# Products of probabilities and values in three batches per head, behind a ring of six places

**Profiler page.** The page is one execution under the profiler, slowest core; times in us unless marked ns, Lnnn a source line. Parts: engine busy times, 40 slices in busy tenths (PEclk is TensorE's granted clock), DMA queues, the critical chain, the costliest instruction groups (busy, mean ns, idle before and its releaser), DMA issues.

```text
span 184.0 us, 3737 instructions; the slowest of 8 cores (180.4 to 184.0 us)
## 1 busy us (share of the span) xinstructions
PE 166.4 (90%) x1355; PEld 108.6 (59%) x1355; DVE 111.4 (61%) x268; ACT 95.5 (52%) x204; POOL 67.8 (37%) x114
## 2 busy tenths in 40 slices
PE   6369999979979699999999999799699999999993
PEld 5258695745633334444444433343599999999991
DVE  1397238686597496996998569029607555555121
ACT  3259513622584568686867756673734433343211
POOL 8991056014751011340512082440002666664400
PEclk9999999988999999999999999999889999999998
DMA  6899101476816460073829503726003430000003
GB/s 147 228 331 321 32 0 53 149 147 166 195 46 157 106 200 0 3 216 144 271 80 276 170 0 111 212 86 220 9 0 114 115 74 0 4 0 0 4 0 114
DMA packets 11711, 20.70 MB, mean 113 GB/s; under 512 B 2557, under 2 KB 5117, under 8 KB 11565
## 3 DMA queue, kind: packets, MB, share of 16 engines
q1 hardware_dynamic: 11504, 20.42, 38.4%
q10 hardware_dynamic: 189, 0.04, 0.1%
HBM read 18.32 MB, written 2.10 MB: 111 GB/s over the span
## 4 chain that ended last, share of the span: by engine, by line
PE 74%; issue 6%; DMA 6%; DVE 4%; POOL 4%; ACT 4%; SPq 1%; DVEq 0%; POOLq 0%
PE banks L1339 18%; PE banks L1210 9%; PE banks L1233 8%; PE banks L1351 8%; PE banks L1183 7%; PE banks L1104 5%; PE banks L1133 4%; DMA x_in<-in_x_keys 4%; PE banks L1076 3%; DMA q_stack<-neg_max_t 2%; PE banks L1250 2%; PE banks L1092 2%; PE banks L1083 2%; PE banks L1213 1%; ACT probs L694 1%
## 5 line engine op out<-in xcount | busy, mean ns | idle before, releaser
L913 DVE CUSTOM_DVE_ANT_0 masked<-banks,mask 128x1024 bf16<-128x1024 f32 (+3 forms) x64 | 46.3, 753 | 14.7 <-PE banks L1183 14.2
L694 ACT ACTIVATE probs<-banks 128x512 f32<-128x512 f32 (+3 forms) x88 | 42.4, 524 | 21.2 <-PE banks L1213 17.3
L1210 PE MATMUL banks<-q_stack,k_stack 115*128 115x512 bf16 (+1 forms) x96 | 30.3, 332 | 1.5 <-DMA q_stack<-neg_max_t 1.5
L1183 PE MATMUL banks<-k_stack,q_stack 112*128 112x512 bf16 (+1 forms) x96 | 24.9, 328 | 2.8 <-DVE maxima L913 2.1
L1339 PE MATMUL banks<-xn_hi,up_hi 128*128 128x256 f32 (+1 forms) x88 | 25.5, 290 | 0.1
L1339 PE MATMUL banks<-xn_lo,up_hi 128*128 128x256 f32 (+1 forms) x88 | 25.4, 288 | 0.0
L1339 PE MATMUL banks<-xn_hi,up_lo 128*128 128x256 f32 (+1 forms) x88 | 25.3, 288 | 0.0
L1233 PE MATMUL banks<-probs,v_all 128*32 128x256 f32 (+7 forms) x448 | 23.9, 297 | 0.0
L563 POOL CAST wd_hi<-wd_raw 128x512 fp32r<-128x512 f32 (+1 forms) x8 | 9.7, 1209 | 27.5 <-PE banks L1351 27.5
L1210 PEld LDWEIGHTS banks<-q_stack,k_stack 115*128 115x128 bf16 x96 | 9.2, 96 | 17.8 <-ACT probs L694 6.6
L565 POOL TENSOR_TENSOR wd_lo<-wd_raw,wd_hi 128x512 fp32r<-128x512 f32 (+1 forms) x11 | 15.6, 1419 | 9.7 <-ACT wd_hi L731 9.1
(11 more groups left out here) (135 smaller groups left out, 290.2 us busy)
## 6 DMA issues: line engine op xcount, KB each, us to landing
up_raw<-in_wgu_t SPq DMA_DIRECT2D x10, 512.0 KB, 6.0
wd_raw<-in_wd_t SPq DMA_DIRECT2D x10, 256.0 KB, 3.6
x_in<-in_x_keys SPq DMA_DIRECT2D x8, 256.0 KB, 7.1
q_rows<-q_rows_dram SPq DMA_DIRECT2D x8, 192.0 KB, 3.7
k_stack<-k_rows_dram SPq DMA_DIRECT2D x6, 192.0 KB, 4.0
w_in<-in_wqkv_t SPq DMA_DIRECT2D x1, 1024.0 KB, 12.5
wo_in<-in_wo_t SPq DMA_DIRECT2D x4, 256.0 KB, 3.0
k_rows_dram<-k_parts SPq DMA_DIRECT2D x2, 384.0 KB, 3.6
```

The lines of the kernel that those rows point to most:

```text
L694: act.activation(probs[:, (NS * n + j) % PRING, at:at + cols], ring_ps[i % ERING][:, 0:cols], ACT.Exp, scale=SCALE).then_inc(ring_read, 1)
L913: dve.tensor_tensor_reduce(masked[:, i % MRING, 0:w], max_ps[:, b0:b0 + w], mask[:, SEQ - w:], 1.0, NEG, ALU.add, ALU.max, maxima[:, n % 2 ...
L1183: mm = pe.matmul(max_ps[:, b0 + k0:b0 + k1], q_stack[s][0:STACK, g * GCOLS:(g + 1) * GCOLS], k_stack[0:STACK, n, k0:k1], start=True, stop= ...
L1210: mm = pe.matmul(ring_ps[i % ERING][:, at:at + cols], k_stack[0:STACKM, n, t * P:(t + 1) * P], q_stack[s][0:STACKM, q0:q0 + cols], start=T ...
```

**Starting point.**

| what | value |
|---|---|
| time, median of 3 runs | 186.53 us (185.79 to 187.24) |
| profiled execution, its time | 185.88 us |
| span of its slowest core | 184.0 us (others from 180.4) |
| TensorE (PE) busy | 166.4 us, 90% |
| VectorE (DVE) busy | 111.4 us, 61% |
| ScalarE (ACT) busy | 95.5 us, 52% |
| GpSimd (POOL) busy | 67.8 us, 37% |
| chain that ended last, PE's share | 74% |
| value products, busy time on PE outside the last head | 23.9 us, 448 records |
| PE's wait at head 1's first scores for the landing of the maxima | 1.46 us |
| PE's wait in head 7 for the joined values, ahead of a projection at 117.02 | 1.22 us |

**Reference program.**

```python
x = x + attention(layernorm(x), Wq, Wk, Wv, Wo)
x = x + (silu(ln(x) @ w_gate.T) * (ln(x) @ w_up.T)) @ w_down.T
# attention, for each key/value head n and its 4 query heads:
logits = q @ k.T * scale          # q, k after rotary embedding
logits = where(causal, logits, lowest)
out    = softmax(logits) @ v      # then out @ Wo.T
```

**Modification.** The value products of a head were issued one step at a time: step 0 after unit 5, step 1 after unit 7, steps 2, 3 and 4 after units 8, 9 and 10, steps 5 and 6 after units 0 and 1 of the next head. They are now issued in three batches: steps 0 and 1 after unit 7, steps 2 and 3 after unit 9, steps 4, 5 and 6 after unit 1 of the next head. In the last head, steps 4 to 6 come behind the last unit. The ring of probabilities has six places instead of four. The products, their operands and their number are the same; the tables that use the last two places of the ring at the start move with them.

```diff
-PRING = 4
+PRING = 6
...
+        VALUES_TIMES = {LAST_UNIT[3]: [(0, 0), (0, 1)], LAST_UNIT[5]: [(0, 2), (0, 3)], 1: [(1, 4), (1, 5), (1, 6)]}
...
-                    j = UNITS[e][0]
-                    if e == LAST_UNIT[j] and j >= 2:
-                        times_values(n, j - 2)
-                    if e < 2 and n >= 1:
-                        times_values(n - 1, NS - 2 + e)
+                    for behind, j in VALUES_TIMES.get(e, []):
+                        if n >= behind:
+                            times_values(n - behind, j)
...
-            times_values(NKV - 1, NS - 2)
-            times_values(NKV - 1, NS - 1)
+            for j in range(4, NS):
+                times_values(NKV - 1, j)
```

**Effect.** Change in run time: -1.6%.

The median went from 186.66 us (4 runs of the kernel before) to 183.78 us (4 runs, 183.30 to 184.53), a ratio of 0.9841 with a 95% interval of 0.9808 to 0.9874. That is 2.9 us less, faster by 1.6%.

A forecast was written before the change was run, and what follows sets the result against it. TensorE was taken to set the pace mid-attention, busy 8.31 of 8.31 us per head. Savings of 1.8 + 0.7 + 0.4 + 0.5 = 3.4 us gave a forecast of 183.2 us, range 181.2 to 185.6.

The forecast's parts named there:

- fixed price on TensorE: Value products in every head: each batch saved gives about 0.24 us, four per head 0.95 us.
- The deeper ring: Ring of probabilities: it adds no instruction, so it has no term in the sum.
- Not all of the 0.95 us reaches the end: Ahead of the scores of g=5: a 0.3 us wait for the mask of g=7, leaving 0.6 us in heads 1, 3, 5.
- ScalarE's ring of score banks: Ahead of the scores of g=5: ScalarE's ring is near its limit where the 0.3 us wait is expected.
- Heads 2 and 4: VectorE has 7.93 us of work in 8.32 there, so no more than 0.35 us comes out.
- Head 0: It waits 1.46 us for the landing of its maxima and gives nothing.
- Heads 5 to 7: Head 5 gives 0.6 us, head 6 0.4 us ahead of its turn and the joined-values wait, head 7 0.5 us.
- The sum: Savings over the heads: 1.8 + 0.7 + 0.4 + 0.5 = 3.4 us.
- The way to the other side: 1 us bursts empty, then overfill three score banks; late maxima cost every head more than saved: 187.5 us; slower by over 1% 0.05.

**Why the prediction was right, and which terms were off.**

The main cause: a group of value products (probabilities times values) between scores has a fixed price on TensorE for going in and out, and three groups per head instead of seven save four of them. One small bf16 product put between two value products, with all else in its new place, cost 0.26 us; four per head put 1.04 us back on each of heads 1 and 3, and the kernel took 188.7 us (ratio 1.007 to the kernel before) against the change's 183.8 us (ratio 0.984). The prediction had 0.24 us per group and 0.95 us per head from the starts of two groups before. The starts of all groups give 0.97 us: 2.95 us per head before against 2.38 us now, and about 0.1 us for each of the four entries that are gone. The Trainium skill, in TensorEngine Tiling (Array Packing), Key Properties, says that a change of tiling mode drains TensorE. The traces agree in that the way from tiles of 32 output rows to the full array has a price even where the type stays: an f32 projection on the full array takes 0.96 us behind f32 value products, and 0.86 to 0.93 us between bf16 products of the full array. No run changed the type or the tiles of the value products alone.

- The deeper ring gets no term in the sum, since it adds no instruction: right. With six places alone the kernel took 186.8 us against 187.2 us, and a head 8.32 us.
- Not all of the 0.95 us reaches the end. The products of key tile 0 stood between the scores of two row maxima, g=7 and g=5, and without them TensorE waits there, for VectorE to read g=7 through its mask: right in place, low in size. The wait was put at 0.3 us and measured 0.44 us, so heads 1 and 3 gave 0.50 us each (8.31 to 7.81) and not 0.6. With those products put back in that place the period fell to 7.60 us, though that is a group more.
- ScalarE's ring of score banks is near its limit in the same place: right. About 0.2 of the 0.44 us are waited for a score bank. With the scores of g=5 moved behind the turn (the transpose of the next head's maxima) and one more unit of scores, TensorE waited ahead of the turn, 0.40 us for ScalarE to free a bank or 0.16 us for GpSimd to split the maxima, and a head still took 7.78 us. Three chains end here close together, and to relieve one moves the wait to the next.
- Heads 2 and 4 give no more than 0.35 us, for VectorE's 7.93 us of work: right, 0.30 us (8.31 to 8.01). With the reciprocals there cut from 128 columns to one, 0.95 to 0.16 us each, they took 7.81 us like their neighbours.
- Head 0 gives nothing: from its turn to head 1's, the cores took 9.1 to 12.0 us before and 8.7 to 10.2 us after, set by the landing of the maxima and, on the one core with 12.0 us, by a lower clock behind that wait. The medians, 9.77 and 9.53 us, are no clear gain.
- Heads 5 to 7 were mis-sized, and this is the largest miss: 0.6, 0.4 and 0.5 us were forecast, 1.5 us, and 1.14 us came. From head 5's turn to head 6's 0.43 us were saved (9.22 to 8.79 us), as TensorE then waits 0.54 us for GpSimd to split head 7's maxima, a wait that was not in the sum. From there to the last projection it was 0.71 us, after the wait for the joined values had grown from 1.22 to 1.44 us.
- The sum was 3.4 us, and the stretches add up to 2.77 us (1.63 + 0.43 + 0.71); the medians differ by 2.9 us. The forecast of 183.2 us stands 0.6 us below the measured 183.78 us. That the medians come so near to the stretches is in part luck, since the slowest core of an execution also carries landings and clock that the sum leaves out.
- The way to the other side, bursts that overfill the score banks, so that ScalarE turns the maxima late and every head waits for their landing, showed only in part: one or two heads on two of eight cores, 0.57 to 0.93 us each (one of these three waits, 0.71 us, is put down to ScalarE in the profile). These were the two slowest cores, so the metric felt it. The cause named there does not show. ScalarE began to copy the turned maxima out 0.26 us after the turn, against 0.33 us before. A shorter head does leave less time for the landing, 3.18 us from a turn to the next head's first scores (65.35 to 68.53) against 3.43 us before (91.18 to 94.61). Before, four of eight cores already lost 0.2 to 0.4 us between the turns of heads 5 and 6.

What stays open is the time in all of the variant with four groups per head, where the products of key tile 0 stand apart. Its heads are shorter by 0.21 us where they should be, and yet it took 184.6 us, with an interval that overlaps the change's. Half the granted clock behind a wait in head 7 cost four cores 1.35 to 1.58 us in its profile; with that wait filled, the clock held there and the time was 184.55 us. A second loss of the kind follows the wait for the maxima ahead of head 1's first scores. Two cores with four groups and three cores with the wait in head 7 filled were granted the lower clock there and took 11.4 to 11.8 us from head 0's turn to head 1's, and the slowest core was one of them each time; in the change's own profile no core was, and it was at most 10.2 us. This looks like chance more than like the fourth group: the kernel before had one such core, and two variants with three groups, the one with the scores of g=5 moved and the one with the reciprocals cut, had one and three. One profile of each kernel does not settle it, and that wait was not filled in any run.

**What to carry to other kernels.**

Where TensorE alternates between column-tiled products and full-array ones, count the changes of kind and not only the columns: here each group costs about 0.25 us on top, and a ring deep enough to gather two or three groups buys it back. Before gathering, see what work stood in front of each place where TensorE needs another engine's read, since filler taken from there turns into a wait; the group next to the tightest such place is the one to leave. When a core-wide maximum is the metric, a saving of 2.8 us on six of eight cores is only as good as what the two late ones keep.

**What the runs showed of the hardware that was not expected.**

- A wait of TensorE of 1.71 us in head 7 was followed by a clock of 0.66 to 0.75 (mean of 115 to 120 us, so partly at the 1.2 GHz level) on four of eight cores, and by 1.00 on the other four, in one execution of one program. Waits of 1.22 and 1.44 us in the same place, in the kernels before and after, were followed by 1.00 on all eight. With 22 small products in that wait, all eight kept 1.00. The same stretch cost 19.5 to 19.7 us at the lower clock and 18.1 us at the higher. The Trainium skill, in TensorE: Matmul & The Clock Gate, Part 1: The HAM clock gate, names the lower level as the idle default and the upper one as what activity releases; the run with the filled wait agrees.
- The length of a wait alone does not decide it. Over the eight profiles of this case, waits of 1.62 to 2.21 us ahead of head 1's first scores were followed by the lower level on eleven cores, and waits of 1.62 to 2.78 us in the same place by 1.00 on twelve. From head 0's turn to head 1's the eleven took 11.4 to 12.0 us, and no other core more than 11.0 us.
- A full-array f32 projection of 512 columns takes 0.96 us behind value products of 32 output rows, which are f32 too, and 0.86 us at two of its places between bf16 products of the full array, on all eight cores of the kernel after.
